# The first attention pass in 16 units of two PSUM banks, with products between them that nobody reads

## The chip, the cores and the metric

One Trainium2 chip; the kernel runs on one of its cores. The metric is the device time of one execution in microseconds (us), as the median of several runs. TensorE (PE) multiplies matrices into PSUM, which has 8 banks of 512 fp32 values in each of 128 partitions; VectorE (DVE) and ScalarE (ACT) read PSUM; GpSimd (POOL) gathers table rows by DMA; SyncE (SP) issues the other DMAs. The engines run their own queues in order and meet only at semaphores.

## The reference

Four layers, each an attention (or, in the last one, an autocorrelation) against a context of 154 rows and then a feed-forward stage, on x of 2 x 1024 x 256 (fp32, 16 heads of 16):

```python
x = x + _L0_xattn_ref(_layernorm(x), ctx, ctx, ...)      # 154 keys, 16 heads of 16
x = x + _L0_ffn_ref(_layernorm(x), ...)                  # ternary weights
x = x + _L1_xattn_ref(_layernorm(x), ctx, ...)
x = x + _L1_ffn_ref(_layernorm(x), ...)                  # top 8 of 4096 rows of a table, gathered
x = x + _L2_xattn_ref(_layernorm(x), ctx, ctx, ...)      # rotary positions
x = x + _L2_ffn_ref(_layernorm(x), ...)                  # 8 experts
x = x + _L3_xattn_ref(...)                               # autocorrelation
x = x + _L3_ffn_ref(...)

# one attention
scores = einsum('bthd,bshd->bhts', Q, K) / sqrt(DH)
P = softmax(scores, axis=-1)
out = einsum('bhts,bshd->bthd', P, V).reshape(B, Tq, D) @ Wo + b_o
```

## The kernel before

The 2048 tokens are cut into 4 chunks of 512 tokens (4 tiles of 128). `schedule()` writes the phases in order: keys and values of a layer (`kv`), attention of a chunk (`attn`), feed-forward of a chunk (`ffn0` to `ffn3`) and the parts of the last layer. Layers 0, 1 and 2 have an `attn` phase for each of the 4 chunks, twelve in all. Each engine has one program that walks through the phases; `enter` waits until the other engines have left the phase before, so an `attn` phase starts together on TensorE, VectorE and ScalarE, as soon as the last of them gets there.

The softmax wants the largest score of each token and head before it takes exponentials, so a phase goes over the scores twice.

- First pass (TensorE L490 to L497, VectorE L1232 to L1238): scores with tokens on the partitions. Heads lie in bands of 32 rows: `band(z)`, z from 0 to 3, holds two heads (`PAR`) in each of two groups g. A unit is a tile i of 128 tokens and a group g, so `MAX_UNITS` has 8. A unit issues four products, one for each band, of 32 rows by 128 weights and 2 x 154 = 308 columns (L495), into four banks: 0 to 3 for even units and 4 to 7 for odd ones. The last product raises `at_p1`; VectorE then takes the maximum over the 154 keys (L1235, 4 bands x 2 heads at once) into `m4` and raises `at_mx`. From the third unit on TensorE first waits for the maximum of the unit before the last, whose banks it writes. Half-way (u == 3) VectorE may run gather steps of the layer-1 feed-forward, which are spread over later phases by the counts in `STEPS`.
- Between the passes (L498 to L502, L875): TensorE turns `m4` by four transposes into bank 0 and raises `at_mt`, ScalarE copies it to `mt` and raises `at_mts`, and TensorE waits for that.
- Second pass (L504 to L560): scores with keys on the partitions, by `pair` (L512, two bands, 512 columns, and bf16 products at L515 that subtract the maxima) and `others` (L525, L529, the keys over 128), exponentials on ScalarE (L889, L893), and `weigh` (L539, L542) for the values. `front` (L441) transposes the next input and `stack` (L452) makes the queries of the next phase in between. After it come the division by the sums, two more transposes (L568, L573) and the output product (L578).

A fp32 product appears in the trace as two instructions, each with its load of weights (PEld). `ident` is the 128 x 128 identity and `wattn` holds the weights of the layer's attention.

Of the kernel before, what the change touches and what calls it, by code (L numbers as in the profile page):

```python
# [7 lines left out]
ALU, ACT, AX = mybir.AluOpType, mybir.ActivationFunctionType, mybir.AxisListType  # L8

P = 128  # L10
STOP = None
B, T, D = 2, 1024, 256
S = 154
# [3 lines left out]
TI = CH // P  # L17
# [17 lines left out]
SWAP = [lane ^ 1 for lane in range(32)]  # L35

BANDS, PAR = 4, 2
MAX_UNITS = [(i, g) for i in range(TI) for g in range(2)]
NU = len(MAX_UNITS)
NEXPS = 12  # L40

# [49 lines left out]
def build(nc, io, stop=None):  # L91
# [34 lines left out]
    with ctx:  # L126
        def sb(name, shape, dt=FP):
            return ctx.enter_context(nc.sbuf_tensor(name, shape, dt))
# [21 lines left out]
        wattn = sb("wattn", [P, max(AN, CN)])  # L150
# [8 lines left out]
        psum = ctx.enter_context(nc.psum_tensor("psum", [P, 8, 512], FP))  # L159
# [7 lines left out]
        ident = const[:, KC["ident"]]  # L167
# [12 lines left out]
        keysm = bufB[:, 0:KEYS_N].rearrange("p (g b a s) -> p g b a s", a=PAR, g=2, b=B)  # L180
# [10 lines left out]
        m4 = bufB[:, M4_AT:MT_AT].rearrange("p (i n) -> p i n", i=TI)  # L191
# [5 lines left out]
        def band(z):  # L197
            return slice(32 * z, 32 * z + 32)
# [4 lines left out]
        def vrest(b):  # L203
# [18 lines left out]
        at_p1, at_mx, at_mt, at_mts, at_s2, at_ex, at_pv, at_sel, at_mz = (  # L222
            sem(s) for s in ("at_p1", "at_mx", "at_mt", "at_mts", "at_s2", "at_ex", "at_pv", "at_sel", "at_mz"))
# [204 lines left out]
        def _(eng):  # L428
            mm = eng.matmul
# [51 lines left out]
            def attn(n, layer, c):  # L481
                k, b = instance(n), c // 2
# [3 lines left out]
                q = queries[:, k % 2]  # L486
# [1 line left out]
                    eng.wait_ge(at_sel, 1)  # L488
                    eng.wait_ge(at_mz, 1)

                for u, (i, g) in enumerate(MAX_UNITS):
                    if u >= 2:
                        eng.wait_ge(at_mx, NU * k + u - 1)
                    for z in range(BANDS):
                        ins = mm(psum[:, 4 * (u % 2) + z, 0:PAR * S], q[band(z), g, i * P:(i + 1) * P],  # L495
                                 keysm[band(z), g, b, :, 0:S], start=True, stop=True)
                    ins.then_inc(at_p1, 1)  # L497
                eng.wait_ge(at_mx, NU * (k + 1))  # L498
                for i in range(TI):
                    ins = eng.transpose(psum[:, 0, i * P:(i + 1) * P], m4[:, i, :], ident)  # L500
                ins.then_inc(at_mt, 1)
                eng.wait_ge(at_mts, k + 1)  # L502

                def pair(g, half, par):  # L504
# [60 lines left out]
                for G in range(G4):  # L565
                    eng.wait_ge(at_ou, 4 * k + G + 1)
                    for i in range(TI):
                        ins = eng.transpose(psum[:, G, i * P:(i + 1) * P], oun[:, G, i * P:(i + 1) * P], ident)  # L568
                    ins.then_inc(at_tt, 1)
                for g in range(2):  # L570
                    eng.wait_ge(at_on, 4 * k + 2 * g + 2)
                    for i in range(TI):
                        ins = eng.transpose(psum[:, 4 + g, i * P:(i + 1) * P], onorm[:, i, g * P:(g + 1) * P], ident)  # L573
                    ins.then_inc(at_tb, 1)
                eng.wait_ge(at_ot, 2 * (k + 1))
                for i in range(TI):
                    for g in range(2):
                        ins = mm(psum[:, i, 0:D], ot[:, g, i * P:(i + 1) * P], w("wo")[:, g, :],  # L578
                                 start=g == 0, stop=g == 1 and layer != 1)
                    if layer == 1:  # L580
                        ins = mm(psum[:, i, 0:D], valid[:, 0:P], wattn[0:1, AC["bo"]], start=False, stop=True)
# [482 lines left out]
        def _(eng):  # L1064
# [162 lines left out]
            def attn(n, layer, c):  # L1227
                k = instance(n)
                enter(eng, "dve", n)
                if k == 0:  # L1230
                    eng.wait_ge(at_mz, 1)
                for u, (i, g) in enumerate(MAX_UNITS):  # L1232
                    at = 4 * (u % 2)
                    eng.wait_ge(at_p1, NU * k + u + 1)
                    eng.reduce_max(m4[:, i, :].rearrange("p (z r) -> p z r", z=BANDS)[:, :, PAR * g:PAR * g + PAR],  # L1235
                                   psum[:, at:at + BANDS, 0:PAR * S].rearrange("p z (a s) -> p z a s", a=PAR), AX.X).then_inc(at_mx, 1)
                    if u == 3:
                        gather_steps(gather.take(STEPS[f"attn{layer or 1}"][0]))  # L1238
                if not is_tail(n):
                    front(next_front(n))  # L1240
# [529 lines left out]
```

## Time and profile before

| | |
|---|---|
| median of 3 runs | 2034.48 us (2033.75 to 2034.53) |
| profiled execution: its own time | 2023.83 us |
| profiled execution: span | 2021.9 us |
| TensorE busy | 1545.3 us (76%) |
| VectorE busy | 1190.1 us (59%) |
| GpSimd busy | 531.5 us (26%) |
| ScalarE busy | 415.2 us (21%) |
| mean granted TensorE clock | 0.819 |

The span runs from the first to the last instruction of one profiled execution; the runs of the median are others. The granted clock is TensorE's, as a share of 2.4 GHz; in this kernel it is 1.00 or 0.50 at any time, and a number between them is a mean over a stretch. Busy time of TensorE counts products from start to modelled end, and they overlap, so it is no measure of columns.

### The profile page before, as it was taken

What the parts mean: (1) busy time and instruction counts of PE and PEld (TensorE: products, weight loads), DVE (VectorE), ACT (ScalarE), POOL (GpSimd) and SP (SyncE); (2) the same over time, 40 slices, a digit from 0 to 9 for tenths busy, and PEclk for the clock granted to TensorE, in tenths of its full rate; (3) what the DMA queues carried; (4) which work ended last, traced back from release to release, by engine and by line L of the source; (5) the groups of instructions that cost most, each with busy time, mean ns of one, the idle gap of its engine ahead of it and who ended that gap; (6) DMA issues with size and microseconds to landing.
All of it is one profiled execution on the core that took longest, in us unless ns stands there. A gap on an engine that the chain in (4) does not pass through costs nothing.

```text
span 2021.9 us, 17548 instructions
## 1 busy us (share of the span) xinstructions
PE 1545.3 (76%) x5550; PEld 736.7 (36%) x5550; DVE 1190.1 (59%) x4042; ACT 415.2 (21%) x695; POOL 531.5 (26%) x561
## 2 busy tenths in 40 slices
PE   6888789988576578556578577757838889898998
PEld 3332356543323224122224333333314454344544
DVE  4334433233668968867859877885965243331665
ACT  0333331122122132121022113203201311100110
POOL 1000000000265353475247726744720000011000
PEclk8877799988867778577877767877866899999999
DMA  4000000010276263385356926864730101110000
GB/s 153 1 0 1 0 27 0 1 47 0 54 178 164 81 147 105 109 204 151 99 151 188 195 78 162 192 135 118 185 76 1 43 9 60 50 53 24 11 11 21
DMA packets 54780, 166.09 MB, mean 82 GB/s; under 512 B 14368, under 2 KB 18912, under 8 KB 53536
## 3 DMA queue, kind: packets, MB, share of 16 engines
q0 software_dynamic: 40960, 134.25, 27.4%
q1 hardware_dynamic: 13728, 30.72, 4.5%
q8 instruction: 44, 0.72, 0.1%
q14 instruction: 48, 0.39, 0.1%
HBM read 160.12 MB, written 4.82 MB: 82 GB/s over the span
## 4 chain that ended last, share of the span: by engine, by line
PE 53%; DVE 27%; POOL 5%; issue 5%; ACT 4%; DMA 4%; ACTq 0%; DVEq 0%; SPq 0%; POOLq 0%
POOL ring L1572 5%; PE psum L718 5%; PE psum L512 5%; DVE bufB L1235 5%; DVE x_sb L1082 4%; PE psum L525 4%; PE psum L777 3%; DVE ring L1077 3%; PE psum L539 3%; PE psum L622 3%; PE psum L631 3%; PE psum L788 3%; PE psum L542 2%; PE psum L495 2%; PE psum L659 2%
## 5 line engine op out<-in xcount | busy, mean ns | idle before, releaser
L1572 POOL DMA_INDIRECT ring<-in_table,rowid x512 | 506.2, 989 | 761.1 <-DVE prob L1363 325.9
L1082 DVE SCALAR_TENSOR_TENSOR x_sb<-ring,ew,x_sb 128x256 f32<-128x256 f32 x512 | 246.5, 481 | 4.9
L1077 DVE CUSTOM_DVE_ANT_0 ring<-xg,ring 128x256 f32<-128x256 f32 x512 | 213.0, 416 | 7.5 <-DMA ring<-in_table,rowid 7.5
L495 PE MATMUL psum<-bufB 32*128 32x308 f32 x768 | 113.9, 698 | 123.0 <-DVE bufB L1235 70.5
L1558 POOL TENSOR_TENSOR x_sb<-x_sb,wattn 128x256 f32<-128x256 f32 x32 | 22.1, 723 | 538.2 <-ACTq L276 331.2
L688 PE MATMUL psum<-xt,wf 128*128 128x512 f32 x320 | 149.8, 625 | 5.1 <-DVE bufA L1385 4.0
L1235 DVE TENSOR_REDUCE bufB<-psum 128x8 f32<-128x1232 f32 x96 | 133.4, 1435 | 16.5 <-PE psum L495 16.3
L1161 DVE TENSOR_TENSOR x_sb<-x_sb,psum 128x256 f32<-128x256 f32 x128 | 50.3, 418 | 134.3 <-PE psum L631 55.3
L512 PE MATMUL psum<-bufB 32*128 32x512 f32 x384 | 110.0, 1012 | 22.8 <-ACT bufA L889 13.8
L1253 DVE RECIPROCAL bufA<-psum 128x16 f32<-128x16 f32 x48 | 12.0, 249 | 193.8 <-PE psum L568 193.8
L718 PE MATMUL psum<-wf,xt 128*128 128x512 f32 x256 | 117.4, 616 | 0.6 <-DVE x_sb L1456 0.5
L495 PEld LDWEIGHTS psum<-bufB 32*128 32x128 f32 x768 | 46.6, 271 | 184.8 <-DVE bufB L1235 126.0
L700 PE MATMUL psum<-wf,bufA 128*128 128x256 f32 x320 | 83.0, 419 | 30.3 <-DVE x_sb L1396 30.3
L841 ACT ACTIVATE thalf<-dots 128x4 f32<-128x4 f32 x128 | 26.1, 204 | 388.1 <-DVE dots L1077 387.7
L441 PE MATMUL psum<-const,xa 128*128 128x128 f32 x224 | 40.4, 340 | 81.9 <-DVE xa L1157 81.9
L1089 DVE SCALAR_TENSOR_TENSOR ew<-dots,prob 128x4 f32<-128x4 f32 x128 | 20.1, 157 | 133.5 <-ACT thalf L841 103.4
L688 PEld LDWEIGHTS psum<-xt,wf 128*128 128x128 f32 x320 | 62.8, 201 | 89.1 <-issue 74.1
L525 PE MATMUL psum<-bufB 32*64 32x512 f32 x192 | 73.0, 847 | 15.6 <-ACT bufB L893 9.3
L889 ACT ACTIVATE bufA<-psum 128x1024 f32<-128x1024 f32 x72 | 71.1, 1022 | 59.7 <-PE psum L515 39.3
L1456 DVE SCALAR_TENSOR_TENSOR x_sb<-psum,bufA,x_sb 128x256 f32<-128x256 f32 x128 | 61.7, 484 | 33.9 <-PE psum L718 29.3
L700 PEld LDWEIGHTS psum<-wf,bufA 128*128 128x128 f32 x320 | 62.1, 206 | 52.1 <-DVE x_sb L1396 40.7
L788 PE MATMUL psum<-bufA,bufB 128*128 128x512 f32 x160 | 70.9, 604 | 7.4 <-DMA bufA<-scr_roll 6.2
(229 smaller groups left out, 2352.6 us busy)
## 6 DMA issues: line engine op xcount, KB each, us to landing
ring<-in_table,rowid POOLq DMA_INDIRECT x512, 4.6
wf<-in_ffn SPq DMA_DIRECT2D x1, 3848.0 KB, 12.9
wattn<-in_attn SPq DMA_DIRECT2D x3, 1282.0 KB, 7.6
ring<-in_ffn SPq DMA_DIRECT2D x1, 2696.5 KB, 17.6
bufA<-scr_roll SPq DMA_DIRECT2D x4, 592.0 KB
wf<-in_ffn SPq DMA_DIRECT2D x1, 2304.0 KB, 8.1
wf<-in_ffn SPq DMA_DIRECT2D x1, 2184.0 KB, 7.9
scr_corr<-ring SPq DMA_DIRECT2D x4, 520.0 KB, 2.6
```

The costliest lines, as they stand in the source:

```text
L495: ins = mm(psum[:, 4 * (u % 2) + z, 0:PAR * S], q[band(z), g, i * P:(i + 1) * P], keysm[band(z), g, b, :, 0:S], start=True, stop=True)
L512: mm(bank(2 * half + z), keysm[r, g, b, par, 0:P], q[r, g, :], start=True, stop=False)
L525: mm(psum[64 * z:64 * z + 64, 4, :], keyr[r, g, b, :], q[r, g, :], start=True, stop=False, skip_group_check=True)
L688: ins = mm(bank(2 * (m % 2) + r), gu[:, kt, m, r, :], x[:, kt, :], start=kt == 0, stop=kt == KT - 1)
L700: ins = mm(psum[:, y % 5, 0:D], hm2[:, m, i * P:(i + 1) * P], down[:, m, :], start=m == ms[0], stop=m == ms[-1])
L718: ins = mm(bank(y % 4), x[:, kt, i * P:(i + 1) * P], w3("we")[:, kt, e * 512:(e + 1) * 512], start=kt == 0, stop=kt == KT - 1)
L788: ins = mm(bank(2 * g + N), vst(b, g)[:, u, :], roll(2 * b + g)[:, at:at + 512], start=u == 0, stop=u == U - 1)
L889: act(probs[G % 3][:, par:4:2, :], psum[:, 2 * half:2 * half + 2, :], ACT.Exp).then_inc(at_ex, 1)
L1077: return eng.tensor_tensor_reduce(row, xg[c % 3][:, i, :], row, 1.0, 0.0, ALU.mult, ALU.add, dots[:, g % 4, j:j + 1])
L1082: return stt(x, ring[:, GRP * (g % (RING // GRP)) + j, D:2 * D], ew[:, g % 4, j:j + 1], x, ALU.mult, ALU.add)
L1235: eng.reduce_max(m4[:, i, :].rearrange("p (z r) -> p z r", z=BANDS)[:, :, PAR * g:PAR * g + PAR], psum[:, at:at + BANDS, 0:PAR * S].rearra ...
L1572: eng.indirect_dma_start(ring[:, s * GRP + j, :], None, io["table"], bass.IndirectOffsetOnAxis(ap=rowid[c % 3][:, at + j:at + j + 1], axis ...
```

## The change

A unit becomes a tile, a group and a half: two bands instead of four, 16 units instead of 8, in banks 0 and 1 for even units and 2 and 3 for odd ones. VectorE takes 16 maxima over half as many values each, and runs its gather steps after the eighth of them (u == 7). Banks 4 to 7 are free in the pass; TensorE puts a product of the identity with 256 columns of `wattn` into bank 5 after every unit, and one with 512 columns after the four transposes, ahead of its wait for ScalarE's copy. Nothing reads bank 5 until `weigh` writes it anew; the products raise no semaphore.

```diff
-MAX_UNITS = [(i, g) for i in range(TI) for g in range(2)]
+MAX_UNITS = [(i, g, half) for i in range(TI) for g in range(2) for half in range(2)]
...
-                for u, (i, g) in enumerate(MAX_UNITS):
+                def keep_busy(columns):
+
+                    mm(psum[:, 5, 0:columns], ident, wattn[:, 0:columns], start=True, stop=True)
+
+                for u, (i, g, half) in enumerate(MAX_UNITS):
                     if u >= 2:
                         eng.wait_ge(at_mx, NU * k + u - 1)
-                    for z in range(BANDS):
-                        ins = mm(psum[:, 4 * (u % 2) + z, 0:PAR * S], q[band(z), g, i * P:(i + 1) * P],
-                                 keysm[band(z), g, b, :, 0:S], start=True, stop=True)
+                    for z in range(2):
+                        r = band(2 * half + z)
+                        ins = mm(psum[:, 2 * (u % 2) + z, 0:PAR * S], q[r, g, i * P:(i + 1) * P],
+                                 keysm[r, g, b, :, 0:S], start=True, stop=True)
                     ins.then_inc(at_p1, 1)
+                    keep_busy(256)
                 eng.wait_ge(at_mx, NU * (k + 1))
                 for i in range(TI):
                     ins = eng.transpose(psum[:, 0, i * P:(i + 1) * P], m4[:, i, :], ident)
                 ins.then_inc(at_mt, 1)
+                keep_busy(512)
                 eng.wait_ge(at_mts, k + 1)
...
-                for u, (i, g) in enumerate(MAX_UNITS):
-                    at = 4 * (u % 2)
+                for u, (i, g, half) in enumerate(MAX_UNITS):
+                    at = 2 * (u % 2)
                     eng.wait_ge(at_p1, NU * k + u + 1)
-                    eng.reduce_max(m4[:, i, :].rearrange("p (z r) -> p z r", z=BANDS)[:, :, PAR * g:PAR * g + PAR],
-                                   psum[:, at:at + BANDS, 0:PAR * S].rearrange("p z (a s) -> p z a s", a=PAR), AX.X).then_inc(at_mx, 1)
-                    if u == 3:
+                    eng.reduce_max(m4[:, i, :].rearrange("p (z r) -> p z r", z=BANDS)[:, 2 * half:2 * half + 2, PAR * g:PAR * g + PAR],
+                                   psum[:, at:at + 2, 0:PAR * S].rearrange("p z (a s) -> p z a s", a=PAR), AX.X).then_inc(at_mx, 1)
+                    if u == 7:
                         gather_steps(gather.take(STEPS[f"attn{layer or 1}"][0]))
```

## Rows read from the trace of the kernel before

**Rows 1.** The page: its head, the chain's shares, two lines of part 5.
```profile
span 2021.9 us, 17548 instructions
...
PE 53%; DVE 27%; POOL 5%; issue 5%; ACT 4%; DMA 4%; ACTq 0%; DVEq 0%; SPq 0%; POOLq 0%
...
L495 PE MATMUL psum<-bufB 32*128 32x308 f32 x768 | 113.9, 698 | 123.0 <-DVE bufB L1235 70.5
...
L1235 DVE TENSOR_REDUCE bufB<-psum 128x8 f32<-128x1232 f32 x96 | 133.4, 1435 | 16.5 <-PE psum L495 16.3
```

**Rows 2.** Timelines, fourth first pass: start us, us, engine, line, operation [idle before].
```profile
211.21 1.32 PE L495 MATMUL psum<-bufB 32*128 32x308 f32 x16 [0.61 <-DVEq L276]
...
212.16 9.52 DVE L1235 TENSOR_REDUCE bufB<-psum 128x8 f32<-128x1232 f32 x7 [1.11 <-PE psum L495]
221.87 1.44 DVE L1235 TENSOR_REDUCE bufB<-psum 128x8 f32<-128x1232 f32 x1 [0.18 <-PE psum L495]
```

**Rows 3.** Stretches of that phase: us, PE, PEld, DVE, ACT, POOL busy, PEclk, DMA, GB/s.
```profile
211.20:220.20 9.00, 5.33 (x56) 2.35 (x56) 8.04 (x6) 0.00 (x0) 2.77 (x4) 1.00 0.01 2
...
229.10:241.40 12.30, 12.30 (x44) 4.37 (x44) 5.27 (x6) 5.38 (x7) 0.00 (x0) 0.50 0.00 0
241.50:244.10 2.60, 2.60 (x10) 0.66 (x10) 0.00 (x0) 1.02 (x1) 0.00 (x0) 0.50 0.00 0
244.20:258.00 13.80, 12.21 (x66) 3.22 (x59) 0.00 (x0) 6.33 (x9) 0.00 (x0) 1.00 0.01 1
```

**Rows 4.** Timeline of TensorE in its second pass, clock 0.50.
```profile
229.10 2.14 PE L512 MATMUL psum<-bufB 32*128 32x512 f32 x6 [1.33 <-ACT bufA L889]
230.97 0.63 PE L515 MATMUL psum<-bufB 32*128 32x512 bf16 x2
...
240.87 0.66 PE L515 MATMUL psum<-bufB 32*128 32x512 bf16 x4
241.46 2.08 PE L539 MATMUL psum<-bufA,bufB 128*128 128x512 f32 x2
243.47 1.37 PE L542 MATMUL psum<-bufA,bufB 128*32 128x512 f32 x8
```

**Rows 5.** The same timeline further on, clock 1.00.
```profile
244.77 1.13 PE L512 MATMUL psum<-bufB 32*128 32x512 f32 x4
245.73 0.38 PE L515 MATMUL psum<-bufB 32*128 32x512 bf16 x2
...
246.95 0.38 PE L515 MATMUL psum<-bufB 32*128 32x512 bf16 x2
247.26 1.13 PE L539 MATMUL psum<-bufA,bufB 128*128 128x512 f32 x2
248.32 1.06 PE L542 MATMUL psum<-bufA,bufB 128*32 128x512 f32 x8
```

**Rows 6.** Timeline: weight loads of the output product of the second phase, clock 1.00.
```profile
91.03 3.32 PEld L578 LDWEIGHTS psum<-wattn,bufA 128*128 128x128 f32 x16 [0.93 <-ACT bufA L920]
```

**Rows 7.** Stretches as in rows 3, over other first passes.
```profile
39.30:50.20 10.90, 8.27 (x48) 3.09 (x48) 10.34 (x9) 0.00 (x0) 0.78 (x2) 0.50 0.00 1
...
541.00:572.00 31.00, 11.13 (x66) 4.83 (x67) 19.44 (x49) 0.62 (x3) 23.69 (x25) 0.50 0.85 193
...
1349.00:1368.00 19.00, 9.87 (x66) 4.18 (x67) 18.16 (x41) 0.41 (x2) 7.59 (x8) 0.62 0.45 112
1534.00:1548.00 14.00, 11.31 (x68) 5.01 (x68) 11.15 (x8) 0.00 (x0) 0.00 (x0) 0.51 0.00 1
```

**Rows 8.** Timeline of VectorE: first and last maxima of two later first passes.
```profile
556.87 2.78 DVE L1235 TENSOR_REDUCE bufB<-psum 128x8 f32<-128x1232 f32 x2
...
568.74 2.79 DVE L1235 TENSOR_REDUCE bufB<-psum 128x8 f32<-128x1232 f32 x2 [0.18 <-PE psum L495]
...
1009.58 2.78 DVE L1235 TENSOR_REDUCE bufB<-psum 128x8 f32<-128x1232 f32 x2
...
1018.49 2.79 DVE L1235 TENSOR_REDUCE bufB<-psum 128x8 f32<-128x1232 f32 x2 [0.18 <-PE psum L495]
```

## The prediction, made before the changed kernel ran

> **What bounds the kernel now.** I read the page first, then the granted clock by stretches, then the timelines of TensorE and VectorE. The chain that ended last is TensorE's for 53% of the span and VectorE's for 27% [rows 1]: a change that makes TensorE longer inside a stage reaches the end of the kernel. The stage at hand is the first pass of the twelve attention phases: products of L495 into PSUM, and a maximum over them on VectorE, L1235, eight of 1.435 us in each pass [rows 1]. In the fourth phase VectorE runs seven of them in 9.52 us without a gap, the eighth after 0.18 us; from the first product at 211.21 to the end of the last maximum, 223.31, are 12.1 us, of which 11.5 are maxima [rows 2]; where more of the pass lies at half clock, such a gap stands before every second maximum, which makes up to 12.6. So the pass is VectorE's today: four bands of 32 rows run side by side, TensorE is busy 5.33 of 9.0 us and waits for VectorE the rest of the time [rows 3].
>
> The second thing to see is the clock. In that pass it is 1.00 (2.4 GHz) up to 220.2. In the first half of the second pass it is 0.50 (1.2 GHz), although TensorE is busy for 12.30 of the 12.3 us from 229.1 [rows 3], with 32-row products and some 128-row transposes. It is 0.50 for another 2.6 us of 128-row products alone, and 1.00 after them [rows 3]. From 244.2 on 32-row and 128-row work alternate at 1.00 and the clock stays [rows 3]. In the first pass (from 39.3 us on) and in the seven passes from 541 us on the level is 0.50 nearly throughout: the windows over those seven read 0.50 four times, then 0.53, 0.62 and 0.51; the first, the highest and the last stand in the rows [rows 7]. So eight of the twelve passes work at half clock, and four (the second to the fifth) at full clock for most of their length.
>
> **What the change costs per unit.** It cuts the pass into 16 units of two bands and puts a product of 128 rows and 256 columns behind each. Work is neither removed from VectorE (the same columns in 16 pieces of 616 instead of 8 of 1232) nor from TensorE. Two things are new. Two bands take as long as four did, since the four ran side by side, and the 128-row product between units keeps the two halves from overlapping. And TensorE changes twice per unit between 32-row and 128-row work.
>
> A fp32 product is two instructions. Sixteen weight loads of L578, one for each instruction of 256 columns, take 3.32 us, so an instruction of 256 columns is (3.32 - 0.19) / 15 = 0.21 us at full clock and one of 512 is 0.42 [rows 6]; at half clock twice that.
> - At 1.00: a pair of the second pass starts at 244.77 and its bf16 products at 245.73: 0.96 us for weights and two instructions of 512 columns on two bands [rows 5]. A unit has 308 columns, so 2 x 204/512 x 0.42 = 0.33 less: 0.63. The change to 128 rows: from 246.95 to 247.26 are 0.31, less the 0.21 of one bf16 instruction: 0.10. The 128-row product: 247.26 to 248.32, 1.06 us with weights and the change out of it [rows 5], less 0.42 for half the columns: 0.64. Sum 1.37 us.
> - At 0.50: 229.10 to 230.97, 1.87, less 0.67: 1.20; 240.87 to 241.46, 0.59, less 0.42: 0.17; 241.46 to 243.47, 2.01, less 0.84: 1.17 [rows 4]. Sum 2.54 us.
> The lower bound is that weights and changes hide: 2 x 0.25 + 2 x 0.21 = 0.92, or 1.84 at half clock. I take 1.37 and 2.54, as the rows show these very changes exposed.
>
> A maximum of half the columns is at least 0.72 us, half of 1.435 [rows 1]; I take 0.8, an estimate with some fixed part in it. TensorE's unit is longer than that at either clock, so TensorE becomes the bound of the pass. The wait for the maximum two units back falls away: 0.95 us from product to maximum (211.21 to 212.16, [rows 2]) plus 0.8 is less than two units, 2.74. The extra product stands in TensorE's queue before that wait, and nobody waits for its bank; what is queued behind it is the next unit, and VectorE waits for that.
>
> **Which clock it gets.** Nothing in the trace runs exactly this mix. The two nearest stretches are the busy one at 0.50 (32-row products with a few 128-row instructions between) and the one at 1.00 from 244.2 (32-row and 128-row in turn): each kept the level that it had [rows 3]. The new unit, 32-row products on two of four bands and then a 128-row product, lies between these, and is unlike the 2.6 us of 128-row work alone that stood before the return. I take it that the mix keeps the level it finds: four passes at 1.00, eight at 0.50.
>
> The Trainium skill ("TensorE: Matmul & The Clock Gate", section "Why this matters for your kernels") asks for TensorE to be kept busy without a break to have the full clock. The row of 12.30 us busy in 12.3 at 0.50 speaks against reading that as any products [rows 3]; by the page all twelve passes would come to 1.00, which is the first rival below.
>
> **The sum, in differences.**
> - Four passes at full clock: 15 units x 1.37 + 0.95 + 0.8 = 22.3 us for about 12.4 (between 12.1 and 12.6): +9.9 each, +40.
> - Six passes in which VectorE arrives late, so that the first two units are ready (the row of the first maximum names no idle time, [rows 8]). From the first maximum: 0.8, then 13 units x 2.54 = 33.0, then the last unit to its maximum, 0.95 + 0.57 for the slower unit, and 0.8: 36.1. Before: 1009.58 to 1021.28 = 11.7 in three of them, and 556.87 to 571.53 = 14.7 in the three that have a gather step in the middle [rows 8]; that step now lies beside TensorE's work, hence the smaller difference. +24.4 x 3 + 21.4 x 3 = +137.
> - The first pass (first unit at 1.00) and the last one: 15 x 2.54 + 2.3 = 40.4 for 12.6, one unit less slow in the first: +26.6 and +27.8, +54.
> - The product of 512 columns behind the transposes. At 0.50 it is 2.01 (as L539, [rows 4]) and the wait that it fills, for ScalarE's copy, is about 1.0 shorter than that: +1 in eight passes, +8. At full clock it fits, and the transposes run faster than today: -0.5.
> - The second pass. In the four it starts at 1.00, but TensorE then waits for the first exponentials as it does today, and after the stretch of 211.2, with TensorE waiting for 3.7 of 9.0 us, the clock was 0.50 by 229.1 [rows 3]: I give it 0.5 us each, with the line above -4. In the eight, the last 128-row product, the transposes and the 512 columns stand in a row of more than 3 us, which is like the 2.6 us of 128-row work before the return of the clock [rows 3]; it may come back there, and be lost at the exponentials again. Held to the end of today's slow part it would gain about 6 us (two instructions of a pair take 1.87 us there and 0.96 at 1.00, [rows 4, 5], and waits for ScalarE stay); lost at once, 0. I take 2.5, nearer to lost, as the other waits show: -20.
> - The doubled count of maxima and semaphores lies beside TensorE: 0; without that cover it would cost 8 x 0.16 = 1.3 us a pass (0.16 is what two maxima of 0.8 have over one of 1.435). The gather step is at the same half of the pass (u of 7 for 3): 0.
> Sum: 40 + 137 + 54 + 8 - 4 - 20 = +215 us. The profiled execution took 2023.8 us, its span of 2021.9 and 1.9 around it; the sum makes 2239 of it. The median of the runs is 2034.5, 0.5% above that execution; the difference is added to it: 2034.5 + 215 = 2250 us, rounded.
>
> **Bounds.** With the hidden changes (0.92 and 1.84) the same sum is 4 x 3.1 + 3 x 15.3 + 3 x 12.3 + 34 + 8 - 4 - 20 = +113: 2147. If the four full-clock passes fall to 0.50 too, 17 us each are added to the forecast: 2318. A loss can't turn to a gain here by unit cost alone.
>
> **Rivals.**
> 1. The products bring the clock back to 1.00 in every pass, after two units. Late passes then take 0.8 + 13 x 1.37 + 1.75 = 20.4: +8.7 x 3 + 5.7 x 3; the other two +9.8 each; 2.4 us per pass for the slow units; four as above, and the same 20 off in the second pass: 43 + 20 + 19 + 36 - 20 = +98, 2132. For it: the units follow each other without a wait. Against: the busy stretch at 0.50 [rows 3]. If besides the second pass held 1.00 in all twelve, 6 us each in place of the 24: 2084.
> 2. Faster. One mechanism: weights and row changes hide (0.92 a unit) and the clock is 1.00 in both passes of all phases. The pass costs about +3 in nine phases and 0 in three, and the second pass gives 6.5 in twelve: 27 - 78 = -51, 1983. It decides from the point where a unit is under about 1.2 us at 1.00 (15 x 1.2 + 1.75 = 19.7, against 12.4 + 6.5 = 18.9). Against: the rows have 1.37 and changes in the open.
> 3. The products don't do what they are for: they hide in TensorE's waits, the clock stays as it is, and VectorE goes on to bound the pass: 0.95 + 16 x 0.8 = 13.7 for 12.4, +1.3 x 12 = +16: 2050. Against: a unit of TensorE would have to fit in 0.8 us, and streaming alone is 0.92.
>
> **How the numbers follow.** Forecast 0.65, rival 1 with 2132 0.16, its second form with 2084 0.07, rival 2 0.05, rival 3 0.04, and 0.03 for something between 2 and 3 that ends within 0.2% (4 us, about what a measurement of this kernel can tell from no change). The predicted time is the forecast's, 2250. The range leaves out all but the forecast and rival 1 (0.19): from 2110, rival 1 with a slightly cheaper unit, to 2320, the forecast with all four other passes fallen to half clock. Faster 0.05, same 0.03, slower 0.92.
>
> **What would show it.** In the changed profile the products of a first pass should follow each other with no wait for VectorE, 16 units at 1.4 us where the clock is 1.00 and 2.5 us where it is 0.50; VectorE should be idle between its maxima, which last 0.8 us each, waiting for TensorE. The pass at 1003 us should be some 36 us long, at a granted clock near 0.50, and the second pass behind it should be a few us shorter at most. I am wrong if the window over a late pass reads near 1.00 (rival 1 or 2), if a unit at 1.00 takes under 1.2 us, or if the maxima run without gaps (rival 3).

## The result, and the profile after

| | before | after |
|---|---|---|
| median of 4 runs each | 2034.12 us (2030.21 to 2034.53) | 2214.57 us (2212.88 to 2221.19) |
| profiled execution, its span | 2023.83 us, 2021.9 | 2213.26 us, 2211.3 |
| mean granted TensorE clock | 0.819 | 0.830 |

The ratio is 1.0898 [1.0871, 1.0925]: slower by 180 us, between the medians. The span of the profiled execution grew by 189.4 us; that of before (2023.83 us) lies 6 us under the fastest of its four runs, so the spans make the change about 9 us larger than the medians do, and which rows of the next table hold these 9 is not shown. I cut both spans at the same four places of each of the twelve phases and summed over the phases:

| us, sum over twelve phases | before | after | difference | predicted |
|---|---|---|---|---|
| first pass: first product to end of last maximum | 202.7 | 426.4 | +223.7 | +231 |
| gap: from there to the first product of the second pass | 23.0 | 27.5 | +4.5 | +6 |
| second pass: from there to the last output product | 509.8 | 465.0 | -44.8 | -22 |
| all the rest of the span | 1286.4 | 1292.4 | +6.0 | 0 |
| span | 2021.9 | 2211.3 | +189.4 | +215 |

The head of the page of after, its chain and three lines of its part 5:

```profile
span 2211.3 us, 18460 instructions
...
PE 61%; DVE 20%; POOL 5%; issue 4%; DMA 4%; ACT 4%; ACTq 0%; DVEq 0%; SPq 0%
...
L500 PE MATMUL psum<-bufB 32*128 32x308 f32 x768 | 227.7, 682 | 77.6 <-DVEq L276 50.6
...
L1242 DVE TENSOR_REDUCE bufB<-psum 128x4 f32<-128x616 f32 x192 | 152.9, 799 | 220.1 <-PE psum L500 220.1
...
L493 PE MATMUL psum<-wattn,const 128*128 128x256 f32 (+1 forms) x408 | 219.0, 633 | 0.0
```

The chain has moved from VectorE (27% to 20%) to TensorE (53% to 61%) [rows 1]. A maximum lasts 0.799 us, and the idle time before the 192 of them is 220.1 us in sum, every bit of it waiting for the products of L500; before it was 16.5 [rows 1]. The unread products (L493) have no idle time before them at all: they never wait, they make others wait.

TensorE and VectorE in the fourth first pass of after (start, us, engine, line, operation, idle before), where the clock is 1.00:

```profile
244.93 0.79 PE L500 MATMUL psum<-bufB 32*128 32x308 f32 x4 [0.61 <-DVEq L276]
245.65 0.70 PE L493 MATMUL psum<-wattn,const 128*128 128x256 f32 x2
246.28 0.79 PE L500 MATMUL psum<-bufB 32*128 32x308 f32 x4
246.99 0.70 PE L493 MATMUL psum<-wattn,const 128*128 128x256 f32 x2
247.62 0.79 PE L500 MATMUL psum<-bufB 32*128 32x308 f32 x4
...
248.46 0.80 DVE L1242 TENSOR_REDUCE bufB<-psum 128x4 f32<-128x616 f32 x1 [0.55 <-PE psum L500]
249.81 0.80 DVE L1242 TENSOR_REDUCE bufB<-psum 128x4 f32<-128x616 f32 x1 [0.55 <-PE psum L500]
```

Where sixteen products ran together in one group before [rows 2], four now alternate with two of the unread ones, with no wait for VectorE: 246.28 to 247.62 is 1.34 us a unit (1.35 in the mean), and VectorE stands idle 0.55 us before each maximum. In the ninth phase, at 0.50, the same views give:

```profile
1116.95 1.40 PE L500 MATMUL psum<-bufB 32*128 32x308 f32 x4
1118.28 1.22 PE L493 MATMUL psum<-wattn,const 128*128 128x256 f32 x2
1119.43 1.40 PE L500 MATMUL psum<-bufB 32*128 32x308 f32 x4
...
1113.63 1.50 DVE L1242 TENSOR_REDUCE bufB<-psum 128x4 f32<-128x616 f32 x2
...
1118.39 0.80 DVE L1242 TENSOR_REDUCE bufB<-psum 128x4 f32<-128x616 f32 x1 [1.68 <-PE psum L500]
...
1148.16 0.80 DVE L1242 TENSOR_REDUCE bufB<-psum 128x4 f32<-128x616 f32 x1 [1.68 <-PE psum L500]
```

A unit is 1116.95 to 1119.43, 2.48 us; VectorE idles 1.68 us before each maximum, and the pass from its first maximum to the end of the last is 1113.63 to 1148.96, 35.33 us, where it was 11.70 [rows 8]. The granted clock by stretches of after (columns as in rows 3: us, then PE, PEld, DVE, ACT, POOL busy, PEclk, DMA share, GB/s): a pass of the four, that late pass, the turn between the passes, and the second pass behind it:

```profile
246.00:266.00 20.00, 20.00 (x91) 8.80 (x90) 11.88 (x16) 0.00 (x0) 1.76 (x3) 1.00 0.00 1
...
1115.00:1149.00 34.00, 34.00 (x84) 13.59 (x80) 11.36 (x17) 0.00 (x0) 4.22 (x5) 0.50 0.36 91
1149.00:1152.00 3.00, 3.00 (x15) 1.62 (x18) 2.96 (x14) 0.60 (x1) 0.00 (x0) 0.67 0.02 5
1152.00:1180.00 28.00, 21.98 (x128) 6.87 (x120) 13.41 (x59) 13.41 (x21) 15.29 (x16) 1.00 0.62 143
```

TensorE has work in every one of the 20.00 and of the 34.00 us, and the clock is 1.00 in the one and 0.50 in the other. It rises only after 1149, and the second pass then runs at 1.00 for a long stretch. What stands at that point, on TensorE:

```profile
1149.05 1.07 PE L506 MATMUL psum<-const,bufB 128*128 128x128 f32 x4
1149.92 1.56 PE L493 MATMUL psum<-wattn,const 128*128 128x512 f32 x2
1151.41 1.15 PE L519 MATMUL psum<-bufB 32*128 32x512 f32 x8
1152.38 0.40 PE L522 MATMUL psum<-bufB 32*128 32x512 bf16 x4
```

The four transposes and the product of 512 columns take the place of a wait, and the first pairs (L519) are already at full clock: eight instructions from 1151.41 to 1152.38, 0.97 us, where six took 1.87 at 0.50 [rows 4]. In the kernel before, the same phase's clock stayed at 0.50 for the first 16 us of its second pass:

```profile
1023.20:1039.40 16.20, 14.31 (x50) 4.00 (x50) 7.13 (x32) 6.46 (x9) 5.68 (x6) 0.50 0.26 78
```

Of the sum, then: the first passes came out 7 us below the forecast, the second passes gained twice what I had given them, and the rest of the span is 6 us longer without a cause that I can name (in the experiments below, which leave that code alone, it lies anywhere from 1282.6 to 1294.4). The open questions were which part of the change costs what, why the clock doesn't rise in a pass in which TensorE never rests, and where the gain of the second pass comes from.

### The profile page after: what moved, and what is told of

Read it like the earlier page. It is cut to its first block, busy times and chain, and to the rows that moved or that the text cites. A ratio compares the mean times of both kernels' runs of the same rounds, so it can differ in the third digit from the quotient of the medians.

```text
span 2211.3 us, 18460 instructions
## 1 busy us (share of the span) xinstructions
PE 1792.3 (81%) x5958; PEld 847.1 (38%) x5958; DVE 1209.2 (55%) x4138; ACT 414.9 (19%) x695; POOL 528.9 (24%) x561
## 3 DMA queue, kind: packets, MB, share of 16 engines
q0 software_dynamic: 40960, 134.25, 27.5%
## 4 chain that ended last, share of the span: by engine, by line
PE 61%; DVE 20%; POOL 5%; issue 4%; DMA 4%; ACT 4%; ACTq 0%; DVEq 0%; SPq 0%
PE psum L500 9%; PE psum L493 8%; POOL ring L1579 5%; PE psum L725 4%; PE psum L519 3%; DVE x_sb L1089 3%; PE psum L784 3%; PE psum L546 3%; PE psum L629 3%; PE psum L532 3%; PE psum L638 3%; DVE ring L1084 3%; PE psum L795 2%; PE psum L549 2%; DMA ring<-in_table,rowid 2%
## 5 line engine op out<-in xcount | busy, mean ns | idle before, releaser
L500 PE MATMUL psum<-bufB 32*128 32x308 f32 x768 | 227.7, 682 | 77.6 <-DVEq L276 50.6
L1242 DVE TENSOR_REDUCE bufB<-psum 128x4 f32<-128x616 f32 x192 | 152.9, 799 | 220.1 <-PE psum L500 220.1
L493 PE MATMUL psum<-wattn,const 128*128 128x256 f32 (+1 forms) x408 | 219.0, 633 | 0.0
L500 PEld LDWEIGHTS psum<-bufB 32*128 32x128 f32 x768 | 83.4, 264 | 180.7 <-DVE bufB L1242 96.7
L493 PEld LDWEIGHTS psum<-wattn,const 128*128 128x128 f32 x408 | 88.5, 270 | 131.2 <-issue 131.2
L519 PE MATMUL psum<-bufB 32*128 32x512 f32 x384 | 85.4, 744 | 17.3 <-ACT bufA L896 17.3
L882 ACT ACTIVATE bufB<-psum 128x512 bf16<-128x512 f32 x12 | 7.2, 597 | 396.2 <-PE psum L506 396.2
```

The lines of the kernel that those rows point to most:

```text
L493: mm(psum[:, 5, 0:columns], ident, wattn[:, 0:columns], start=True, stop=True)
L500: ins = mm(psum[:, 2 * (u % 2) + z, 0:PAR * S], q[r, g, i * P:(i + 1) * P], keysm[r, g, b, :, 0:S], start=True, stop=True)
L519: mm(bank(2 * half + z), keysm[r, g, b, par, 0:P], q[r, g, :], start=True, stop=False)
```

## Experiments

My theory: the pass is bound by TensorE's unit, which is made long by its 128-row product and the changes of row count, and the clock in it stays as found. The rivals: that the cut into 16 units alone costs most of it; that the unread products are too few or too short to raise the clock; and that the second pass gains through the warm first pass and not through the product of 512 columns. The medians of before differ from chip to chip, so each time stands beside that of before on its own chip. In the tables, "first", "gap", "second" and "rest" are the four sums of the table above, from the profiled execution. A time without a range behind it is that of one execution; twelve executions of the kernel before on one chip lay between 2018 and 2026 us.

### The cut alone: no unread products

```diff
-                    keep_busy(256)
...
-                keep_busy(512)
```

> The 16 units of two banks alone, with none of the added products. Theory (the 128-row product and the changes between 32-row and 128-row work make TensorE the bound): without them units of different bands overlap again, TensorE's 1.35 and 2.48 us a unit are gone, and what is left is the loop from product to maximum and back over two units: (0.95 + 0.8 + 0.05) / 2 = 0.9 us a unit at clock 1.00 and about (1.5 + 0.8 + 0.05) / 2 = 1.2 at 0.50, so a pass of 15 to 20 us for 12.4 before and 22 to 38 now; the clock falls in the first passes as it did before. Time 2070 to 2110 us. Rival (splitting itself, with twice the maxima and semaphores, is what costs): above 2180. Rival (splitting is free): 2030 to 2045.

| us | time | before, same chip | first | gap | second | rest |
|---|---|---|---|---|---|---|
| without unread products | 2089.93 | 2021.91 | 272.3 | 23.0 | 510.1 | 1282.6 |
| after | 2214.57 | 2034.12 | 426.4 | 27.5 | 465.0 | 1292.4 |

VectorE in its late pass, at 0.50 (timeline):

```profile
1057.20 1.51 DVE L1240 TENSOR_REDUCE bufB<-psum 128x4 f32<-128x616 f32 x2 [0.79 <-PE psum L500]
1059.50 1.51 DVE L1240 TENSOR_REDUCE bufB<-psum 128x4 f32<-128x616 f32 x2 [0.79 <-PE psum L500]
```

Two maxima run back to back and VectorE then waits 0.79 us: two units are 2.30 us, 1.15 each, where TensorE's unit of after is 2.48. The profile shows the products of both units as one group of 2.10 us (1058.06 to 1060.16), so without the 128-row product the two halves run beside each other on their own bands. The cut alone costs +69.6 us of first passes (272.3 less 202.7) and nothing elsewhere; the unread products of 256 columns cost the other 154.1. Rival 3 of the prediction had +16 for a cut in which VectorE goes on without gaps; the 0.79 us, once in each two units, are what it left out.

### Half the columns of the unread products

```diff
-                    keep_busy(256)
+                    keep_busy(128)
```

> The change with 128 columns in place of 256 in the product behind each unit. Theory (TensorE's own time is the unit, and its fixed part, weights and changes of rows, stays): a unit of 1.35 - 0.21 = 1.14 us at 1.00 and 2.48 - 0.43 = 2.05 us at 0.50; 3.2 us less in four passes, 5.6 to 6.4 less in eight: about 2155 us, with the clock of each pass as in the change. If the four passes lose the clock for want of the columns, about 10 us more in each: 2195. Rival (VectorE or the semaphores set the unit): unit and time as in the change, 2214 us. Halving the product would save half the excess, to 2125, if its columns were all that costs.

Measured: 2163.72 us (before on this chip 2021.91), 9 us above the theory; first passes 368.1, second 479.4, which is 14 more than in after with the same product between the passes. VectorE at 1.00 and at 0.50, and the clock of the two passes:

```profile
239.41 0.80 DVE L1242 TENSOR_REDUCE bufB<-psum 128x4 f32<-128x616 f32 x1 [0.34 <-PE psum L500]
240.54 0.80 DVE L1242 TENSOR_REDUCE bufB<-psum 128x4 f32<-128x616 f32 x1 [0.34 <-PE psum L500]
...
1086.05 0.80 DVE L1242 TENSOR_REDUCE bufB<-psum 128x4 f32<-128x616 f32 x1 [1.25 <-PE psum L500]
1088.10 0.80 DVE L1242 TENSOR_REDUCE bufB<-psum 128x4 f32<-128x616 f32 x1 [1.25 <-PE psum L500]
```
```profile
237.50:254.00 16.50, 16.50 (x89) 8.58 (x88) 11.72 (x15) 0.00 (x0) 1.64 (x3) 1.00 0.00 1
...
1085.00:1111.00 26.00, 26.00 (x78) 12.60 (x76) 9.91 (x13) 0.00 (x0) 2.85 (x3) 0.50 0.39 95
```

A unit is 1.13 us at 1.00 and 2.05 at 0.50: shorter by 0.22 and 0.43, about the columns alone (2 x 128/512 x 0.42 = 0.21, and twice that, [rows 6]). Carried on to no columns, which is an estimate, 0.92 and 1.62 us stay. Of these 0.50 and 1.01 are the unit's own columns (2 x 308/512 x 0.42, [rows 6]); the other 0.42 and 0.6 are weights and changes of row count, in every unit, however small the product is made. So the exposed costs that I took from the second pass [rows 4, 5] are there in the first pass too, and the lower bound with both hidden (2147) was not open. And the clock of each pass is the same as in after.

### Three long unread products ahead of the units

In the eight passes that begin at half clock, three products of 512 columns stand before the third unit.

```diff
+                    if u == 2 and (k == 0 or k > 4):
+                        for _ in range(3):
+                            keep_busy(512)
```

> The change, and in the eight passes that ran at 0.50 three more products of 512 columns behind the wait of the third unit, when VectorE has come. Theory (the units keep the clock level that they find, and the eight passes pay for entering at 0.50): the three products bring the clock to 1.00, and the units behind them hold it: 13 units of 1.35 in place of 2.48 us, for about 4.5 us: 10 us less in each of eight, 2130 us, and the window over the last ten units of a late pass reads 1.00. Rival (the mix can't hold the clock there, for it was the work ahead of the pass that held it in the other four): the clock is 0.50 again after a few us and the products are only added: 2240 to 2255 us.

Measured: 2148.05 us (before on this chip 2021.91), first passes 362.9, second 473.0. The timeline of the ninth phase, TensorE and then VectorE, and a stretch of that pass:

```profile
1096.36 5.49 PE L493 MATMUL psum<-wattn,const 128*128 128x512 f32 x6 [2.39 <-DVE bufB L1245]
...
1102.86 0.80 DVE L1245 TENSOR_REDUCE bufB<-psum 128x4 f32<-128x616 f32 x1 [5.84 <-PE psum L503]
...
1120.36 0.80 DVE L1245 TENSOR_REDUCE bufB<-psum 128x4 f32<-128x616 f32 x1 [0.55 <-PE psum L503]
```
```profile
1103.00:1121.00 18.00, 17.94 (x80) 7.78 (x79) 10.89 (x14) 0.00 (x0) 0.00 (x0) 1.00 0.34 71
```

Six 128-row instructions in a row raise the clock, and the same units that could not raise it then keep it to the end of the pass: idle 0.55 us before each maximum, as in the fourth pass of after, at a clock of 1.00. In five of the eight passes it went so (k = 0 and 8 to 11; k counts the phases from 0), and with the 5.5 us spent they are still 9.7 to 11.8 us shorter than in after. In the three others the pass has the gather step half-way, and they are 3.1 to 3.7 us shorter:

```profile
609.12 0.80 DVE L1245 TENSOR_REDUCE bufB<-psum 128x4 f32<-128x616 f32 x1 [0.55 <-PE psum L503]
613.07 1.50 DVE L1245 TENSOR_REDUCE bufB<-psum 128x4 f32<-128x616 f32 x2
...
617.62 0.80 DVE L1245 TENSOR_REDUCE bufB<-psum 128x4 f32<-128x616 f32 x1 [1.69 <-PE psum L503]
```
```profile
600.50:614.00 13.50, 11.98 (x53) 5.04 (x51) 8.84 (x22) 0.21 (x1) 7.26 (x9) 1.00 0.80 193
...
618.00:631.00 13.00, 13.00 (x32) 5.27 (x30) 6.28 (x18) 0.60 (x1) 0.13 (x1) 0.50 0.14 41
```

Here 3.95 us lie between one maximum and the next (609.12 to 613.07), in which VectorE gathers; at full clock TensorE runs out of free banks in that time and waits (11.98 us busy of 13.50). The clock is 0.50 after that, and the idle time is 1.69 again. Some 7 us are missing in each of these three passes, which is about the 18 us by which the run is above the forecast. So the mix of after kept either level, and here rose behind 128-row work in a row.

### Without the product of 512 columns

```diff
-                keep_busy(512)
```

> The change without the product of 512 columns behind the transposes; the products behind the units stay. Theory (that product brings the clock back before the second pass in the eight passes at 0.50): the units' time stays as in the change, the wait between the passes is 0.9 us shorter in eight phases, and the second passes there are as slow as before the change, 2.6 to 7 us more each: 2235 to 2250 us. Rival (the dense units bring it back by themselves): 2207 us.

| us | time | before, same chip | first | gap | second | rest |
|---|---|---|---|---|---|---|
| without it | 2245.56 | 2022.01 | 424.8 | 21.2 | 508.1 | 1289.5 |
| after | 2214.57 | 2034.12 | 426.4 | 27.5 | 465.0 | 1292.4 |

The second passes are back at 508.1, within 2 us of before. The clock in the second pass of the same (ninth) phase:

```profile
1169.60:1186.00 16.40, 14.53 (x50) 3.92 (x50) 7.29 (x32) 6.46 (x9) 5.75 (x7) 0.50 0.26 79
1186.20:1198.00 11.80, 10.30 (x53) 2.47 (x52) 3.54 (x15) 6.05 (x9) 9.06 (x10) 1.00 0.76 181
```

It stays at 0.50 for the first 16 us, as before. So these 43 us are there only with the one product per phase, for 6.3 us of longer gap; the units of the first pass, which run without a break ahead of the transposes in this kernel as well, bring nothing by themselves. Whether they help the product is open: added to the kernel before, the same product brings 32 and 23 us in two traces (next experiment).

### That product alone, in the kernel before

```diff
                 ins.then_inc(at_mt, 1)
+                mm(psum[:, 5, 0:512], ident, wattn[:, 0:512], start=True, stop=True)
                 eng.wait_ge(at_mts, k + 1)
```

> The kernel before, with 8 units of four banks, and of the change only the product of 512 columns behind the four transposes. Theory (the transposes, that product and the first two pairs, one behind the other, bring the clock back before the second pass, as the changed kernel's trace shows): the second passes get 2.5 to 6 us shorter, less about 0.9 us for the product itself: about 2.5 us in each of twelve phases, 1990 to 2015 us. Rival (the clock comes back only behind dense first passes): the product is all that is added, 2034 + 12 x 0.9 = 2045 us.

> The kernel before with the one product of 512 columns behind the transposes, again, timed in rounds. By the first look 17 us of 2022 less: a ratio of 0.9915, between 0.988 and 0.995. If the look was a lucky position of the clock's changes, between 0.995 and 1.00.

Measured first: 2004.70 us against 2021.91, second passes 477.3 (509.8 in before), gap 33.7 (23.0). Timed on another chip: 2008.04 us (1993.14 to 2017.03, 9 runs) against 2022.01 (12 runs), a ratio of 0.9917 [0.9886, 0.9948], with second passes of 486.4 in the trace. The product is good for the kernel without the rest of the change. Its runs lie unusually far apart, and its trace shows why that can be: the clock comes back and is lost again inside the second pass. The ninth phase of the first trace, TensorE's third pair and then the clock around it:

```profile
1011.84 1.61 PE L513 MATMUL psum<-bufB 32*128 32x512 f32 x6 [1.11 <-ACT bufA L890]
```
```profile
1010.60:1013.80 3.20, 2.09 (x16) 0.80 (x12) 0.00 (x0) 2.52 (x3) 2.54 (x3) 1.00 0.68 196
1014.00:1024.00 10.00, 9.22 (x28) 2.13 (x26) 6.48 (x28) 3.85 (x7) 2.33 (x3) 0.50 0.22 67
```

TensorE is busy 2.09 of the 3.20 us at 1.00, in which the first exponentials are awaited, and works at 0.50 after them. That the runs differ by the phases in which this happens is borne out for one phase by the two traces: of the 9 us between their second passes, 6.5 lie in the second phase, which took 35.67 us at a mean clock of 1.00 in the one and 42.20 at 0.80 in the other. For the other runs it is not shown.

### A second product where the clock is lost

The kernel before with the product between the passes, and another of 512 columns behind the first two pairs, where TensorE waits for the first exponentials:

```diff
                     for half in range(2):
                         pair(0, half, par)
+                    if par == 0:
+                        mm(psum[:, 5, 0:512], ident, wattn[:, 0:512], start=True, stop=True)
```

> The kernel before with 8 units of four banks; of the change only the product of 512 columns behind the transposes, and one more such product behind the first two pairs of the second pass, where TensorE waits for the first exponentials. Theory (the second pass gains what the clock keeps there, and loses it in that wait): with the wait filled, the clock that came back stays, and the second passes are 4 to 6 us shorter in most phases in place of 0 to 10 in some: 30 to 50 us off the kernel before, a ratio of 0.975 to 0.985. Rival (the clock falls later anyway, at the waits for exponentials further on): as with the 512 columns alone, 17 us less (0.9915), or worse by the 0.9 us of the product in each phase.

Measured: 1982.85 us (1981.56 to 1984.83) against 2022.01, a ratio of 0.9812 [0.9791, 0.9833]: 39 us faster than before, and the lowest ratio of the study. Second passes 459.5, gap 33.7, first 201.4. TensorE at the turn of the ninth phase, and the clock behind it:

```profile
993.55 1.91 PE L502 MATMUL psum<-wattn,const 128*128 128x512 f32 x2
...
997.60 1.12 PE L552 MATMUL psum<-wattn,const 128*128 128x512 f32 x2
998.78 1.61 PE L513 MATMUL psum<-bufB 32*128 32x512 f32 x6
```
```profile
994.90:1004.00 9.10, 8.27 (x39) 2.40 (x38) 1.70 (x8) 4.66 (x6) 3.78 (x4) 0.87 0.42 128
1004.10:1007.50 3.40, 3.40 (x17) 1.20 (x14) 3.36 (x17) 1.51 (x3) 0.71 (x1) 0.50 0.00 0
1007.60:1028.00 20.40, 15.21 (x84) 5.08 (x82) 10.38 (x42) 7.25 (x13) 11.76 (x13) 1.00 0.62 154
```

The pairs of 998.78 show no idle time before them: the product of 1.12 us stands where TensorE waited 1.11 us with one product alone (1011.84 above). The clock is not held all through: it is 0.87 in the first stretch, 0.50 for 3.4 us behind TensorE's next wait, and 1.00 in the last, in which TensorE is busy 15.21 of 20.40 us. With one product alone it was 0.50 for some 10 us here (1014.00 to 1024.00 above). Against that kernel's trace on the same chip the second passes are 27 us shorter in sum, 16.5 of them in the first three phases; in the ninth to the eleventh the mean clock of the second pass is still 0.79 to 0.85.

### More of it

Products behind both rounds of pairs of the first group (two behind the first round in most phases):

```diff
+                    for _ in range(2 if par == 0 and not is_tail(n) else 1):
+                        mm(psum[:, 5, 0:512], ident, wattn[:, 0:512], start=True, stop=True)
```

> The kernel before, with the product of 512 columns behind the transposes, and such products behind both of the first two rounds of pairs of the second pass (two behind the first round where the next input's deviation is taken in between, since ScalarE loads two tables there). Theory (the clock is lost at waits for the exponentials): another 1 to 2 us off most second passes against one product: 1965 to 1980 us, 0.972 to 0.98. Rival (the products now stand in the way of the pairs, 1 us each at 1.00 and 2 at 0.50): 1985 to 2005 us, 0.982 to 0.992.

Measured: 1998.77 us (1998.14 to 2007.11) against 2034.25 (7 runs), a ratio of 0.9835 [0.9807, 0.9864], second passes 465.8. The theory (0.972 to 0.98) fell, and the ratio lies in the rival's range: no better than one such product. The intervals overlap, so whether it is worse is not settled.

### Unread products on the idle bands

In place of the 128-row product, the unread work goes to the two bands that the unit leaves free: two 32-row products into banks of their own, with the other half's operands. The product of 512 columns stays.

```diff
-                    keep_busy(256)
+                    for z in range(2):
+                        r = band(2 * (1 - half) + z)
+                        mm(psum[:, 4 + 2 * half + z, 0:PAR * S], q[r, g, i * P:(i + 1) * P], keysm[r, g, b, :, 0:S], start=True, stop=True)
```

> The change, but the product that nobody reads behind each unit is two products of 32 rows and 308 columns on the two bands that the unit leaves idle (into banks 4 to 7), with no change to 128 rows; the 512 columns behind the transposes stay. Theory (what costs is that the 128-row product can't run beside the unit, and the changes of rows): these run beside the units, TensorE needs 0.52 us a unit at 1.00 and 1.03 at 0.50, and the loop of 0.9 us over two units is the bound: 15 us a pass at 1.00, 16 to 19 where it starts at 0.50; the second passes keep their gain. 2025 to 2060 us. Rival (any product that is added in the pass costs its time): a unit of 1.04 us at 1.00 and 2.06 at 0.50, as with 128 columns of 128 rows: 2150 us or more.

Measured: 2017.24 us (before on this chip 2022.01), somewhat below what I expected; first passes 235.2, second 474.3. VectorE and TensorE in its fourth first pass, and the clock of its second one:

```profile
213.69 1.51 DVE L1244 TENSOR_REDUCE bufB<-psum 128x4 f32<-128x616 f32 x2 [1.07 <-PE psum L500]
215.38 1.51 DVE L1244 TENSOR_REDUCE bufB<-psum 128x4 f32<-128x616 f32 x2 [0.18 <-PE psum L500]
...
215.25 0.53 PE L500 MATMUL psum<-bufB 32*128 32x308 f32 x2
215.26 0.53 PE L505 MATMUL psum<-bufB 32*128 32x308 f32 x2
```
```profile
96.40:110.00 13.60, 11.87 (x128) 5.17 (x128) 11.37 (x16) 0.00 (x0) 2.77 (x4) 1.00 0.01 1
```

The unread products start 0.01 us after the wanted ones and run beside them. A pass is 14.25 us at a clock of 1.00, VectorE with 0.18 us of idle time between pairs of maxima. So it isn't unread work as such that adds 154 us to the first passes in after: it is that the work is 128 rows high and cannot stand beside a unit. Here the first passes are even 37 us shorter than those of the cut alone (235.2 for 272.3), whose fourth pass took 17.81 us at a mean clock of 0.62. The clock is 1.00 in the whole pass for k = 0 to 4 and 11; in the others it rises after some us in the pass.

### The same with the second product

```diff
+                    if par == 0:
+                        keep_busy(512)
```

> The 16 units with the unread 32-row products on the idle bands, the 512 columns behind the transposes, and a further product of 512 columns behind the first two pairs of the second pass. Theory (passes at 1.00 that cost 2 us more than before, and second passes that hold the clock through the first wait): 2 to 4 us off each phase against the same kernel without the last product: 1970 to 2000 us, a ratio of 0.975 to 0.99. Rival (the first pass at 1.00 is worth nothing where VectorE bounds it, so the 8 units of four banks with the same two products are the better): 1990 to 2010, 0.985 to 0.995, behind the 0.981 of that kernel.

Measured: 2018.33 us (2008.17 to 2020.67) against 2034.25, a ratio of 0.9903 [0.9871, 0.9934]; first passes 239.0, second 473.5. Both products stand where the fastest kernel (0.9812) has them. Against that one it is ahead by 15.7 us in the gaps (18.0), behind by 14.0 in the second passes and by 37.6 in the first (239.0 against 201.4), which decides. The theory fell: the last product was to take 2 to 4 us off each phase, and the second passes are 473.5 us with it and 474.3 without (one trace each). Why it pays in the kernel of 8 units and not here is open. In the 8 units, which VectorE bounds, a full clock is worth little in the first pass: 11.84 us at 0.95 in the second phase of the fastest kernel, 12.66 at 0.57 in the first phase of before. In the 16, two maxima of half the columns come every 1.69 us (213.69 to 215.38 above) for one of 1.435 [rows 1], and a pass of 14.25 us at 1.00 is longer than the 12.1 to 12.7 of the first five passes of before, at a mixed clock. In the first five passes and the last the difference makes 14 of the 37.6 us; the other 24 lie in the sixth to the eleventh, which have a mean clock of 0.58 to 0.84 here.

## Why the prediction was right, point by point

- **The bound.** Right: TensorE's unit took VectorE's place. Taken 1.37 and 2.54 us, measured 1.35 and 2.48; a maximum taken as 0.8, measured 0.799. That weights and changes of row count stand exposed, which I took from the second pass, is confirmed by the run with 128 columns.
- **The clock of each pass.** Right in all twelve: 1.00 in the second to the fifth, 0.50 in the eight others. One reading on the way was too high: of the four passes of before that I called at full clock for most of their length, the second and the third were at 1.00 for some 5.5 us of 12.4 (mean 0.72). They did begin at 1.00, and in after the mix kept the level of the start, but for the first pass: that one began at 1.00 behind a wait of 1.69 us (0.61 ahead of the second pass) and was at 0.50 from 1.4 us on, as the prediction had it. The Trainium skill ("TensorE: Matmul & The Clock Gate", section "Why this matters for your kernels") would have TensorE kept busy without a break for full clock. The 34.00 us busy of 34.00 at 0.50 in after contradict that for this mix, as far as the profile's busy time goes, whose ends are modelled: by the run with 128 columns some 0.6 of each 2.48 us are weights and changes of row count, and at 1.00, where the level stayed, 0.42 of each 1.35. The six 128-row instructions in a row of the run with three long products agree with it, since 1.00 came behind them. Rival 1, which had the units bring the clock back, falls.
- **First passes.** Predicted +40 for the four, +137 for six and +54 for the first and last; measured +38.1, +133.5 and +52.1. The rest is the 2% or so by which the units were taken too long.
- **The gather step.** Right: in the three passes that have it, two spacings at it are 3.94 and 1.02 us, together two units of 2.48. It lies beside TensorE's work in after. That this cover is gone when TensorE runs at full clock was seen only in the run with three long products.
- **The gap.** Predicted +8 in the eight and -2 in the four. Measured: +0.3 to +0.95 in each of the eight, +6.2 in all, and -0.44 in each of the four.
- **The second pass: the mis-sized term.** I gave the eight 2.5 us each, nearer to "lost at once" than to 6, and the four about 0.5 each. Measured: 2.6 to 6.9 in the eight, 35 us in all, and 9.7 in the four, of which 6.2 in the fifth phase alone. The cause that I named, transposes and product in a row, is right, as the run without that product shows (second passes 508.1 for 465.0); the return held longer than I took it to. The long stretch at 1.00 in the ninth phase (1152 to 1180, with TensorE busy 21.98 of 28.00 us) shows that a wait for the exponentials (1.09 us there, before the third pair) need not lose it. The forecast was 35 us above the measured median. By the spans it is 26 of these: 23 from the second passes, 9 from first passes and gaps, less the 6 of the rest. The other 9 are that the medians lie 180 us apart and the two profiled spans 189; that of before is 0.5% under its median, that of after 0.1%.
- **Rivals 2 and 3.** Both wanted weights and changes hidden or VectorE as the bound. In after VectorE waits before nearly all of the 192 maxima (the first two of a late pass find their products ready). What would have come nearest to rival 3 is the version with the unread work on the idle bands, which in its one run is 5 us under the median of before.

Why the change is slower although it raises the mean clock from 0.819 to 0.830: its part that pays (43 us less in the second passes with the one product per phase than without it) is outweighed by two that cost in the first passes, the cut (70 us) and the 128-row products in it (154 us).

## What to carry to other kernels

Filler work, which nobody reads, paid in this kernel where TensorE waits already, at the turn between two stages, though not each time it was put there (a second one did not behind 16 units). It did not pay as 128-row work inside a loop whose engine is another's: there it made TensorE the bound. Cost filler by its whole unit, with its weights and the change between 32 and 128 rows, since these stay when its columns go; and place it on row bands that are idle, if it must stand in a loop. Ask of a higher clock which stage would end sooner by it: a first pass that VectorE bounds gained 0.8 us of 12.7.

## What the runs showed of the hardware that was not expected

- One unread 128-row product of 512 columns (1.56 us in after) behind four transposes brought the clock of the ninth phase to 1.00 ahead of the second pass instead of 16 us into it; with a second one, at 1.12 us, the kernel before is 39 us faster.
- The clock stays where it is through 34.00 us of 32-row and 128-row products in turn, at 0.50, and through 20.00 us of the same, at 1.00. The level of this mix does not follow from what it does alone, but from what went before. In the first pass of after it began at 1.00 and fell 1.4 us into the mix, with a wait of 1.69 us ahead of it.
- Behind TensorE's wait within the 3.95 us of a gather step the clock was 0.50 in three passes of three. Behind waits for the exponentials it was 0.50 in some places (from 1014.00 with the one product alone, after a wait of 1.11 us) and 1.00 in others (1152 to 1180 in after, through a wait of 1.09 us); what tells them apart is not settled.
- The changes between 32 and 128 rows with the weight loads cost 0.42 us a unit at 1.00 and 0.6 at 0.50, estimated from the units with 256 and with 128 columns, which do not tell weights and changes apart; where all work is 32 rows high, on four bands, two pairs start within 0.01 us of each other.
